# Two counting sorts in a graph network kernel: high one-hots kept in SBUF from the histogram on, chunks ranked in groups of two instead of four and three

## The chip, the cores and the metric

The kernel runs on one core of one Trainium2 chip. The metric is the time of one execution on the device in microseconds (us), the median of several runs. A core has TensorE (PE, matmuls; PEld is its weight load), VectorE (DVE), ScalarE (ACT), GpSimd (POOL), SyncE (SP) and 16 DMA engines. Each engine works through its own list of instructions and waits for the others on semaphores.

## What is computed

Four graph layers run one after another over 50,000 nodes with 64 features and 50,000 edges (src, dst). The change concerns none of their formulas, only how the edges are put in order by node, which all the sums over edges rest on:

```python
edge_index = jnp.stack([src, dst])
x = _layernorm(x + _L0_gnn_ref(x, edge_index, edge_attr_64, ...))      # edge messages, mean by src, MLP
x = _layernorm(x + _L1_gnn_ref(x, edge_index, edge_attr_2, ...))       # spline convolution, max by dst, twice
x = _layernorm(x + _L2_gnn_ref(x, edge_weight, manifold_weights, src, dst))  # ten weighted sums by dst
x = _layernorm(x + _L3_gnn_ref(x, edge_index))                         # normalised sum by src
```

In the first layer the message of an edge is `relu(concat(x[dst], edge_attr_64) @ W1a + b1a)` and is summed over the edges with the same src. Such a sum is made over edges that lie sorted by node, so the kernel first finds the place of every edge in the order by src and in the order by dst.

## The kernel before

Edges are padded to NP = 50,176 and lie as 392 chunks (CO) of 128 edges, one edge of a chunk to a partition. `sort_by` is a counting sort and runs twice: `bysrc` (first sort) and `bydst` (second sort, `messages=True`). A key k is split into a high digit k // 392 (128 values, HI) and a low digit k % 392 (392 values, LO). For a chunk VectorE makes two one-hot matrices in float16 by comparing an iota with the digit: `oh_hi` (128 edges x 128) and `oh_lo` (128 edges x 392). Their product over the edges is a 128 x 392 table of counts by node.

Histogram: `hist_step` in a loop over pairs of steps. A step is 14 chunks (UN); 28 steps (NU) cover all. VectorE writes both one-hots of a chunk into one of seven slots (lines 471 to 482), TensorE adds their product to the PSUM tile `pC` (line 673). Then VectorE turns the counts into the first place of each node.

Ranking: `sort_step` again over 28 steps, two steps to a pass of the loop (`two_steps`; VectorE has the first two steps and the last two outside its loop, the other engines the first two). A step's 14 chunks are worked in four groups q of 4, 3, 4 and 3 chunks (`GROUPS`; `FIRST` is the first chunk of each). The one-hots are made anew, into slots that two groups share in turn. For a group, in the order of each engine's code:

- VectorE (lines 529 to 565): one-hots of the next group (472, 474), then for each chunk of this group a comparison of its keys with the keys of the chunks before it in the group (535; it is (k + 1) * 128 columns wide for the k-th chunk of the group) and a product that picks the looked-up place (541). Each writes a sum through an accumulator read. At a step's end the two are added to the positions (562).
- TensorE (lines 685 to 714): transposes of the high one-hots into `pH` (693), transposes of the spread keys into `pK` (697), the table's update in `pC` (702), then for each chunk a lookup, transposed high one-hot times table, into one of two PSUM banks `pL` (708). A lookup waits for VectorE's pick of two chunks before (`s_rank`).
- ScalarE (lines 605 to 627): copies `pH` to `hiT` (622), which the lookups wait for (`s_hT`), copies `pC` to `tab` (626) for the next group's lookups, and spreads the keys of the next group, `keyB` (612).

Beside the first sort GpSimd gathers 392 times 128 rows of x (line 313). Beside the second the first layer's messages are made: TensorE transposes their inputs (`message_columns`, 648, two parts of 4 and 3) and multiplies (`message_product`, 655 and 658), ScalarE copies (`message_part` 585, `hidden` 590 to 593), and GpSimd scatters 7 blocks of messages (427) and, while ranking, 14 blocks of records (434) a step. Half of the messages fall in the histogram, half in the ranking. `hidden` waits until the scatter of two messages before has landed (`m_sc`), and GpSimd's records wait for a step's positions (`s_pos`). Sorts and later phases are separated by a barrier of all engines (`end_phase`).

Of the kernel before, what the change touches and what calls it, by code (L numbers as in the profile page):

```python
# [4 lines left out]
F32 = mybir.dt.float32  # L5
# [7 lines left out]
P = 128  # L13
# [21 lines left out]
G = 4  # L35
GROUPS = (4, 3, 4, 3)
FIRST = {-2: -7, -1: -3, 0: 0, 1: 4, 2: 7, 3: 11, 4: 14}
# [49 lines left out]
def program(nc, A, out):  # L87
# [48 lines left out]
    with ctx:  # L136
# [179 lines left out]
        def sort_by(name, key_i, pos_i, last, last_f, count, messages=False):  # L316

            with ExitStack() as c:
# [7 lines left out]
                oh_hi = cs("oh_hi", [P, 2 * G, HI], F16)  # L326
                oh_lo = cs("oh_lo", [P, 2 * G, LO], F16)
# [9 lines left out]
                junk = cs("junk", [P, 2, 2 * G, G * P])  # L337
# [14 lines left out]
                if messages:  # L352
# [4 lines left out]
                    pT = ps("m_pT", [P, G * P], F32, c)  # L357
# [12 lines left out]
                PARTS = ((0, G), (G, T - G))  # L370

                with nc.Block(no_gpsimd_drain=True) as block:
# [75 lines left out]
                    def _(dve):  # L448
# [22 lines left out]
                        def onehots(n, k, s):  # L471
                            v.tensor_scalar(oh_hi[:, k, :], iota_lo[:, 0:HI], hi_f[:, bass.ds(n, 1)], None,
                                            ALU.is_equal).then_inc(s, 1)
                            v.tensor_scalar(oh_lo[:, k, :], iota_lo[:, :], lo_f[:, bass.ds(n, 1)], None,
                                            ALU.is_equal).then_inc(s, 1)

                        def hist_step(i):
                            for k in range(2 * UN):
                                n = i * 2 * UN + k
                                ge(dve, s_cnt, n - T + 1)  # L480
                                onehots(n, k % T, s_oh)
# [47 lines left out]
                        def group(j, q):  # L529
                            p = q % 2  # L530
                            for k in range(GROUPS[q]):
                                r = FIRST[q] + k
                                n = j * UN + r
                                dve.wait_ge(s_T, 2 * (4 * j + q) + 2)
# [10 lines left out]
                        def group_onehots(j, q):  # L545
                            ge(dve, s_upd, 4 * j + q - 1)
                            ge(dve, s_rank, j * UN + FIRST[q - 1])
                            ge(dve, s_eq, j * UN + FIRST[q - 1])
                            for k in range(GROUPS[q]):
                                onehots(j * UN + FIRST[q] + k, (q % 2) * G + k, s_oh2)  # L550

                        def sort_step(j, more=True):
                            for q in range(4):

                                if q < 3:
# [19 lines left out]
                    def _(act):  # L575
# [29 lines left out]
                        def sort_step(i, u):  # L605
                            j, m = 2 * i + u, NU + 2 * i + u
                            for q in range(4):
                                g, p = 4 * j + q, q % 2
# [6 lines left out]
                                if messages:  # L615
                                    if q == 0:
                                        hidden(m - 1, 1 - u, NU // 2 + i - (1 - u))
                                    elif q < 3:
                                        message_part(m, u, q - 1)
# [16 lines left out]
                    def _(pe):  # L636
                        t = nc.tensor

                        t.matmul(pC[:, :], zero16[:, 0:HI], iota_lo[:, :], start=True, stop=False)

# [20 lines left out]
                        def hist_step(i):  # L661
                            for u in range(2):
                                for k in range(UN):
# [9 lines left out]
                                    t.matmul(pC[:, :], oh_hi[:, k % T, :], oh_lo[:, k % T, :], start=False,  # L673
# [9 lines left out]
                        def sort_step(i, u):  # L683
                            j = 2 * i + u
                            for q in range(4):
                                g, p = 4 * j + q, q % 2
                                n0 = j * UN + FIRST[q]
                                pe.wait_ge(s_oh2, 2 * (j * UN + FIRST[q + 1]))
# [3 lines left out]
                                for k in range(GROUPS[q]):  # L692
                                    x = t.transpose(pH[:, p, k, :], oh_hi[:, p * G + k, :], ident16[:, :])
# [7 lines left out]
                                for k in range(GROUPS[q]):  # L701
                                    x = t.matmul(pC[:, :], oh_hi[:, p * G + k, :], oh_lo[:, p * G + k, :],
# [1564 lines left out]
```

## Time and profile before

| | us |
|---|---|
| median of 3 runs (12166.71 to 12178.72) | 12170.47 |
| the profiled execution, its own time | 12178.12 |
| its span, first to last instruction | 12176.3 |
| first sort: histogram, from 27 to 206 | 179 |
| first sort: ranking, from about 212 to 848 | 636 |
| second sort: histogram, from 860 to 1109 | 249 |
| second sort: ranking, from 1119 to 1838; GpSimd's last scatter ends at 1895 | 719 |

Over the whole span VectorE is busy 66%, GpSimd 63%, TensorE 39%, ScalarE 21%. The two sorts fill the first 1,900 us, about a sixth; the spline convolution and its passes follow until about 5,600 us, then the ten rounds of sums, bound by GpSimd's gathers and VectorE. Idle time is put down to what ended it; "issue" means that the engine waited for nothing that the profile shows. Register, wait and branch instructions are not counted as busy.

### The profile page before, as it was taken

To read this page: it belongs to the slowest core of one execution; us is meant where nothing else is said; L and a number is where in the kernel's file an instruction comes from. 1 tells how busy PE (TensorE), PEld (TensorE's weight loads), DVE (VectorE), ACT (ScalarE), POOL (GpSimd) and SP (SyncE) were. 2 spreads that over 40 slices of the span, in tenths; PEclk is the share of its full clock that TensorE was granted. 3 is DMA by queue.
4 is the path that set the end of the run, shared out by engine and by line. 5 is a ranking of instruction groups with operands and counts; after the bars stand their busy time and mean duration, and the time that the engine had idled before them with its cause. 6 is when DMAs were issued, how large, how long until landed. Compare 5 with 4: busy or idle time off the path is not lost. (4 is left out here: it accounts for less than half of the span.)

```text
span 12176.3 us, 99611 instructions
## 1 busy us (share of the span) xinstructions
PE 4699.5 (39%) x20741; PEld 3101.0 (25%) x20741; DVE 8071.4 (66%) x18864; ACT 2558.9 (21%) x5491; POOL 7717.4 (63%) x8043
## 2 busy tenths in 40 slices
PE   6778881688998788773000000000000000000000
PEld 2345441574555655562000000000000000000000
DVE  8887775456774377677666767667676766655548
ACT  0222322122222222232111111111111111111331
POOL 6517771565775277704766767667676776767665
PEclk9998885568998799986555555555555555555555
DMA  2202114343112511063122222222222222333223
GB/s 92 86 19 59 29 27 86 94 91 46 26 26 61 108 25 25 25 157 85 53 49 49 52 49 52 49 49 52 49 52 49 51 49 52 77 91 101 70 81 120
DMA packets 914081, 749.18 MB, mean 62 GB/s; under 512 B 683659, under 2 KB 686860, under 8 KB 913612
## 3 DMA queue, kind: packets, MB, share of 16 engines
q1 hardware_dynamic: 652844, 486.95, 14.0%
q0 software_dynamic: 257152, 259.02, 12.3%
q14 instruction: 314, 2.57, 0.1%
q10 hardware_dynamic: 3744, 0.19, 0.0%
q8 instruction: 27, 0.44, 0.0%
HBM read 391.39 MB, written 354.17 MB: 61 GB/s over the span
## 5 line engine op out<-in xcount | busy, mean ns | idle before, releaser
L313 POOL DMA_INDIRECT round_g<-h_tab,round_ix x3920 | 3698.7, 944 | 1888.7 <-issue 1702.6
L2126 PE MATMUL round_pC<-round_sc,round_A 128*128 128x64 f32 x560 | 184.6, 426 | 4842.5 <-DVE round_sc L2198 4842.5
L1835 PE MATMUL conv_pU<-spl,conv_zT 128*128 128x320 f32 (+2 forms) x4704 | 1541.3, 457 | 52.3 <-DVE conv_cmb L1955 50.2
L2126 PEld LDWEIGHTS round_pC<-round_sc,round_A 128*128 128x128 f32 x560 | 140.1, 311 | 4887.1 <-issue 4887.1
L2195 DVE TENSOR_TENSOR round_msg<-round_g,round_pW 128x896 f32<-128x896 f32 x280 | 471.3, 1683 | 1054.7 <-DMA round_g<-h_tab,round_ix 1054.7
L1835 PEld LDWEIGHTS conv_pU<-spl,conv_zT 128*128 128x128 f32 (+2 forms) x4704 | 826.8, 196 | 463.3 <-issue 247.2
L1792 POOL DMA_INDIRECT mx_n<-conv_rows,conv_nx x784 | 769.0, 981 | 264.3 <-issue 237.7
L427 POOL DMA_INDIRECT r_rows<-m_rr,pos_src x392 | 389.6, 994 | 450.6 <-ACT m_rr L593 330.0
L1785 POOL DMA_INDIRECT conv_g<-y_rows,conv_ix x392 | 390.5, 996 | 409.4 <-DMA conv_ix<-src_d 267.8
L2140 ACT ACTIVATE round_pF<-round_same 128x896 f32<-128x896 f32 x281 | 259.1, 922 | 1847.4 <-DVE round_sc L2198 1835.8
L1879 ACT ACTIVATE conv_zT<-conv_pZ 128x256 f32<-128x256 f32 x784 | 299.3, 382 | 1448.3 <-PE conv_pZ L1825 1448.0
L2198 DVE TENSOR_TENSOR_SCAN round_sc<-round_pF,round_msg 128x896 f32<-128x896 f32 x280 | 566.6, 2023 | 10.4
L1955 DVE TENSOR_TENSOR conv_cmb<-conv_pU,conv_co 128x320 f32<-128x320 f32 x784 | 377.7, 482 | 278.8 <-PE conv_pU L1835 278.2
L1942 DVE TENSOR_TENSOR conv_z<-conv_g,conv_co 128x448 f32<-128x448 f32 x560 | 343.8, 615 | 324.9 <-DMA conv_g<-x_rows,conv_ix 142.8
L1964 DVE TENSOR_REDUCE conv_msg<-conv_cmb 128x64 f32<-128x320 f32 x784 | 535.6, 695 | 0.0
L1785 POOL DMA_INDIRECT conv_g<-x_rows,conv_ix x392 | 388.6, 991 | 211.1 <-issue 116.7
L313 POOL DMA_INDIRECT n_net_ga<-sum_s,n_net_ix x392 | 389.1, 993 | 198.9 <-issue 121.0
L2209 DVE TENSOR_REDUCE round_st<-round_sq 128x14 f32<-128x896 f32 x280 | 304.0, 1086 | 307.6 <-ACT round_sq L2153 307.6
L1825 PE MATMUL conv_pZ<-ident,conv_z 128*128 128x128 f32 (+1 forms) x2352 | 420.4, 289 | 226.2 <-DVE conv_z L1942 127.0
L313 POOL DMA_INDIRECT bysrc_gx<-in_x,dst_i x392 | 383.3, 978 | 153.6 <-issue 124.2
L2207 DVE TENSOR_TENSOR round_fx<-round_sc,round_fx 128x896 f32<-128x896 f32 x280 | 470.4, 1680 | 9.6
L313 POOL DMA_INDIRECT n_z_ga<-z_rows,n_z_ix x392 | 369.8, 943 | 166.0 <-issue 129.4
(375 smaller groups left out, 14188.1 us busy)
## 6 DMA issues: line engine op xcount, KB each, us to landing
h_tab<-round_rows SPq DMA_DIRECT2D x280, 448.0 KB, 2.6
round_g<-h_tab,round_ix POOLq DMA_INDIRECT x3920
mx_n<-bysrc_empty SPq DMA_DIRECT2D x56, 448.0 KB
n_conv_ga<-mx_n SPq DMA_DIRECT2D x56, 448.0 KB, 3.7
pair_sums<-sum_rows SPq DMA_DIRECT2D x28, 896.0 KB, 3.7
sum_g<-r_rows SPq DMA_DIRECT2D x28, 462.0 KB, 3.9
x_rows<-n_net_o SPq DMA_DIRECT2D x28, 455.0 KB, 3.4
xd_rows<-bysrc_gx SPq DMA_DIRECT2D x28, 448.0 KB, 2.5
```

Of the source, the lines that this page charges most:

```text
L313: pool.indirect_dma_start(out=dst[:, t, :], out_offset=None, in_=table, in_offset=bass.IndirectOffsetOnAxis(ap=idx[:, t:t + 1], axis=0)).t ...
L427: pool.indirect_dma_start(out=r_rows[:, :], out_offset=bass.IndirectOffsetOnAxis(ap=pos_src[:, m * T + t:m * T + t + 1], axis=0), in_=rr[m ...
L1785: pool.indirect_dma_start(out=g[b % 2][:, t - b * T, :], out_offset=None, in_=table, in_offset=bass.IndirectOffsetOnAxis(ap=ix[:, t:t + 1] ...
L1792: pool.indirect_dma_start(out=into[:, :], out_offset=bass.IndirectOffsetOnAxis(ap=nx[:, t:t + 1], axis=0), in_=rows[b % 2][:, t - b * T, : ...
L1825: x = t_.transpose(pZ[par][0:w, k, :], zr[:, t, k * P:k * P + w], ident[:, :])
L1835: x = t_.matmul(pU[par].rearrange("p j o -> p (j o)"), zT[par][0:w, k, :], splw[0:w, k, :], start=(k == 0), stop=(k == 2))
L1942: v.tensor_tensor(z[u][:, :, k, :], g[u][:, :, 0:D], co1[:, bass.ds((2 * i + u) * T, T), k:k + 1].to_broadcast([P, T, D]), ALU.mult).then_ ...
L1955: v.tensor_tensor(cmb[par][:, :, :], pU[par][:, :, :], co2[:, bass.ds(n, 1), :].rearrange("p a j -> p j a").to_broadcast([P, KS, D]), ALU. ...
L1964: v.tensor_reduce(by_t(msg[u])[:, t, :], cmb[par].rearrange("p j o -> p o j"), AX.X, ALU.add).then_inc(s_cred, 1)
L2195: v.tensor_tensor(by_t(msg[u]), g[u][:, :, :], cols(at(pW, k), D), ALU.mult).then_inc(s_mul, 1)
L2198: v.tensor_tensor_scan(sc[u][:, :], pF[:, 0:TR * D], msg[u][:, :], 0.0, op0=ALU.mult, op1=ALU.add).then_inc(s_scan, 1)
L2207: v.tensor_tensor(fx[u][:, 0:TR, :], by_t(sc[u]), fx[u][:, 0:TR, :], ALU.add).then_inc(s_fix, 1)
```

## The change

All high one-hots of a sort are written once, in the histogram, into a tile with a place for each of the 392 chunks (100 KB a partition), and the ranking reads them from there. Their address now depends on the loop's counter on VectorE and TensorE. The ranking makes only the low one-hots. A step's 14 chunks are worked in eight groups, six of two chunks and two of one, so that the comparisons (now line 537) are at most 256 columns wide; `junk` (their output) is narrower. The waits and slots of the groups follow the new counts. The message work is spread anew over the groups: the transposes in groups 0 and 3 (before 0 and 1), their copies in 2 and 5 (before 1 and 2), the product after group 6, the last but one (before after group 3, the last). `MT` keeps the parts of the message transposes at 4 and 3.

```diff
-G = 4
-GROUPS = (4, 3, 4, 3)
-FIRST = {-2: -7, -1: -3, 0: 0, 1: 4, 2: 7, 3: 11, 4: 14}
+G = 2
+GROUPS = (2, 2, 2, 2, 2, 2, 1, 1)
+NG = len(GROUPS)
+FIRST = {-2: -2, -1: -1, 0: 0, 1: 2, 2: 4, 3: 6, 4: 8, 5: 10, 6: 12, 7: 13, 8: 14}
+MT = 4
...
-                oh_hi = cs("oh_hi", [P, 2 * G, HI], F16)
-                oh_lo = cs("oh_lo", [P, 2 * G, LO], F16)
+                oh_hi = cs("oh_hi", [P, CO, HI], F16)
+                oh_lo = cs("oh_lo", [P, T, LO], F16)
...
-                        def onehots(n, k, s):
-                            v.tensor_scalar(oh_hi[:, k, :], iota_lo[:, 0:HI], hi_f[:, bass.ds(n, 1)], None,
-                                            ALU.is_equal).then_inc(s, 1)
+                        def onehot_lo(n, k, s):
                             v.tensor_scalar(oh_lo[:, k, :], iota_lo[:, :], lo_f[:, bass.ds(n, 1)], None,
                                             ALU.is_equal).then_inc(s, 1)
...
                                 ge(dve, s_cnt, n - T + 1)
-                                onehots(n, k % T, s_oh)
+                                v.tensor_scalar(oh_hi[:, bass.ds(n, 1), :].rearrange("p a h -> p (a h)"), iota_lo[:, 0:HI],
+                                                hi_f[:, bass.ds(n, 1)], None, ALU.is_equal).then_inc(s_oh, 1)
+                                onehot_lo(n, k % T, s_oh)
...
                         def group_onehots(j, q):
-                            ge(dve, s_upd, 4 * j + q - 1)
+                            ge(dve, s_upd, NG * j + q - 1)
                             ge(dve, s_rank, j * UN + FIRST[q - 1])
                             ge(dve, s_eq, j * UN + FIRST[q - 1])
                             for k in range(GROUPS[q]):
-                                onehots(j * UN + FIRST[q] + k, (q % 2) * G + k, s_oh2)
+                                onehot_lo(j * UN + FIRST[q] + k, (q % 2) * G + k, s_oh2)
...
-                                    elif q < 3:
-                                        message_part(m, u, q - 1)
+                                    elif q in (2, 5):
+                                        message_part(m, u, q // 3)
...
+                        def hi_of(n):
+                            return oh_hi[:, bass.ds(n, 1), :].rearrange("p a h -> p (a h)")
...
-                                    t.matmul(pC[:, :], oh_hi[:, k % T, :], oh_lo[:, k % T, :], start=False,
+                                    t.matmul(pC[:, :], hi_of(n), oh_lo[:, k % T, :], start=False,
...
-                                pe.wait_ge(s_oh2, 2 * (j * UN + FIRST[q + 1]))
+                                pe.wait_ge(s_oh2, j * UN + FIRST[q + 1])
...
-                                    x = t.transpose(pH[:, p, k, :], oh_hi[:, p * G + k, :], ident16[:, :])
+                                    x = t.transpose(pH[:, p, k, :], hi_of(n0 + k), ident16[:, :])
...
-                                    x = t.matmul(pC[:, :], oh_hi[:, p * G + k, :], oh_lo[:, p * G + k, :],
+                                    x = t.matmul(pC[:, :], hi_of(n0 + k), oh_lo[:, p * G + k, :],
...
-                                    if q < 2:
-                                        message_columns(NU + j, u, NU // 2 + i, q)
-                                    if q == 3:
+                                    if q in (0, 3):
+                                        message_columns(NU + j, u, NU // 2 + i, q // 3)
+                                    if q == 6:
                                         message_product(NU + j, u)
```

On VectorE, in the ranking loop of the first sort, one group of three with the one-hots of the group of four ahead of it stood like this (of the four pairs of one-hots, all alike, the last is shown, and of the three chunks of the group two):

```order
L472 ISA
L472 TENSOR_SCALAR bysrc_oh_hi<-iota_lo,bysrc_hi_f 128x128
L474 REGISTER_ALU
L474 TENSOR_SCALAR bysrc_oh_lo<-iota_lo,bysrc_lo_f 128x392
L534 ISA
L535 REGISTER_ALU
L535 SCALAR_TENSOR_TENSOR bysrc_junk,bysrc_rank<-bysrc_pK,bysrc_key_f,before 128x128
L541 SCALAR_TENSOR_TENSOR bysrc_junk,bysrc_rank<-bysrc_pL,bysrc_oh_lo 128x392
L535 REGISTER_ALU
L535 SCALAR_TENSOR_TENSOR bysrc_junk,bysrc_rank<-bysrc_pK,bysrc_key_f,before 128x256
L541 SCALAR_TENSOR_TENSOR bysrc_junk,bysrc_rank<-bysrc_pL,bysrc_oh_lo 128x392
```

Now a group of two with the one-hots of the group of two ahead of it is:

```order
L49 REGISTER_ALU
L474 ISA
L474 TENSOR_SCALAR bysrc_oh_lo<-iota_lo,bysrc_lo_f 128x392
L474 ISA
L474 TENSOR_SCALAR bysrc_oh_lo<-iota_lo,bysrc_lo_f 128x392
L536 ISA
L537 REGISTER_ALU
L537 SCALAR_TENSOR_TENSOR bysrc_junk,bysrc_rank<-bysrc_pK,bysrc_key_f,before 128x128
L543 SCALAR_TENSOR_TENSOR bysrc_junk,bysrc_rank<-bysrc_pL,bysrc_oh_lo 128x392
L537 REGISTER_ALU
L537 SCALAR_TENSOR_TENSOR bysrc_junk,bysrc_rank<-bysrc_pK,bysrc_key_f,before 128x256
L543 SCALAR_TENSOR_TENSOR bysrc_junk,bysrc_rank<-bysrc_pL,bysrc_oh_lo 128x392
```

The high one-hot is gone and the wider comparisons with it; VectorE's loop is 181 rows of the order long instead of 222, and its head stands 48 rows earlier on VectorE (26 instructions, with waits and register settings that the order leaves out). On TensorE, in the same loop, a group of three was:

```order
L688 ISA
L693 MATMUL bysrc_pH<-ident,bysrc_oh_hi 128x128 x3
L695 REGISTER_ALU
L697 MATMUL bysrc_pK<-ident,bysrc_keyB 128x128 x3
L702 MATMUL bysrc_pC<-bysrc_oh_lo,bysrc_oh_hi 128x392 x3
L47 REGISTER_ALU
L708 MATMUL bysrc_pL<-bysrc_tab,bysrc_hiT 128x392 x2
```

and a group of two is now:

```order
L693 REGISTER_ALU
L698 ISA
L698 MATMUL bysrc_pH<-ident,bysrc_oh_hi 128x128
L698 ISA
L698 MATMUL bysrc_pH<-ident,bysrc_oh_hi 128x128
L700 REGISTER_ALU
L702 MATMUL bysrc_pK<-ident,bysrc_keyB 128x128 x2
L707 MATMUL bysrc_pC<-bysrc_oh_lo,bysrc_oh_hi 128x392 x2
L713 MATMUL bysrc_pL<-bysrc_tab,bysrc_hiT 128x392 x2
```

Each high transpose has a register instruction of its own ahead of it, and the lookups follow after two updates instead of three or four.

## Rows read from the trace of the kernel before

**Rows 1.** Windows by stage: us, busy by engine with counts, granted clock, DMA share, GB/s

```profile
27.00:206.00 179.00, 138.68 (x394) 38.10 (x394) 171.30 (x797) 1.91 (x2) 133.88 (x131) 0.93 0.31 98
726.00:728.00 2.00, 2.00 (x4) 0.94 (x4) 1.67 (x9) 0.00 (x0) 0.00 (x0) 0.50 0.00 0
215.00:848.00 633.00, 482.30 (x1960) 241.45 (x1960) 540.93 (x2374) 168.93 (x335) 242.59 (x255) 0.94 0.17 56
1119.00:1838.00 719.00, 617.60 (x2598) 347.30 (x2598) 550.46 (x2373) 212.84 (x472) 536.98 (x550) 0.89 0.12 28
```

**Rows 2.** Waits, 215 to 848: who waited for whom, total us, times, longest

```profile
DVE bysrc_oh_hi L472 <- issue: 51.3, 59, 4.7
DVE bysrc_oh_lo L474 <- issue: 17.1, 11, 2.0
```

**Rows 3.** Timeline, VectorE: start, duration, instruction, idle before it and its end

```profile
703.38 0.56 DVE L541 SCALAR_TENSOR_TENSOR bysrc_junk<-bysrc_pL,bysrc_oh_lo 128x392 f32<-128x392 f32 x1
...
704.15 0.26 DVE L472 TENSOR_SCALAR bysrc_oh_hi<-iota_lo,bysrc_hi_f 128x128 f16<-128x128 f16 x1 [0.20 <-issue]
704.32 0.32 DVE L474 TENSOR_SCALAR bysrc_oh_lo<-iota_lo,bysrc_lo_f 128x392 f16<-128x392 f16 x1
704.55 0.25 DVE L472 TENSOR_SCALAR bysrc_oh_hi<-iota_lo,bysrc_hi_f 128x128 f16<-128x128 f16 x1
...
722.12 0.25 DVE L472 TENSOR_SCALAR bysrc_oh_hi<-iota_lo,bysrc_hi_f 128x128 f16<-128x128 f16 x1 [3.54 <-issue]
```

**Rows 4.** Waits, 855 to 1900 (second sort): GpSimd's, then ScalarE's

```profile
POOL rec_d L434 <- DVEq L564: 15.0, 1, 15.0
...
ACT m_rr L590 <- DMA r_rows<-m_rr,pos_src: 327.1, 47, 9.8
```

**Rows 5.** Instruction queue (packets, MB): 60 to 200, 676.5 to 767.5, 7640 to 8676

```profile
q14 instruction: 2, 0.02, 0.0%
...
q14 instruction: 10, 0.08, 0.3%
...
q14 instruction: 23, 0.19, 0.1%
```

**Rows 6.** Groups by form, 215 to 848: count, busy us, mean ns, idle before

```profile
L535 DVE SCALAR_TENSOR_TENSOR bysrc_junk<-bysrc_pK,bysrc_key_f,before 128x512 f32<-128x512 f32 x56 | 41.7, 746 | 0.0
L535 DVE SCALAR_TENSOR_TENSOR bysrc_junk<-bysrc_pK,bysrc_key_f,before 128x128 f32<-128x128 f32 x112 | 38.3, 342 | 0.4 <-PE bysrc_pK L697 0.4
```

**Rows 7.** Timeline of one group of four: TensorE, then ScalarE's copy

```profile
707.39 0.39 PE L693 MATMUL bysrc_pH<-ident,bysrc_oh_hi 128*128 128x128 f16 x4
707.61 0.60 PE L697 MATMUL bysrc_pK<-ident,bysrc_keyB 128*128 128x128 f32 x4
708.05 0.83 PE L702 MATMUL bysrc_pC<-bysrc_oh_lo,bysrc_oh_hi 128*128 128x392 f16 x4
708.98 1.58 PE L708 MATMUL bysrc_pL<-bysrc_tab,bysrc_hiT 128*128 128x392 f32 x4
...
708.25 0.60 ACT L622 ACTIVATE bysrc_hiT<-bysrc_pH 128x512 f32<-128x512 f16 x1 [3.46 <-PE bysrc_pK L697]
```

**Rows 8.** Groups by form, 215 to 848, ScalarE

```profile
L626 ACT ACTIVATE bysrc_tab<-bysrc_pC 128x392 f32<-128x392 f32 x112 | 55.7, 497 | 5.6 <-PE bysrc_pC L702 3.2
...
L622 ACT ACTIVATE bysrc_hiT<-bysrc_pH 128x384 f32<-128x384 f16 x56 | 27.4, 490 | 272.8 <-PE bysrc_pK L697 272.8
```

**Rows 9.** VectorE's fused register instructions: count, ns min/median/max, first and last start

```profile
L472 DVEq FUSED_REGOPS  x354: 53/57/71, 45.3 to 199.8; - x177
...
L83 DVEq FUSED_REGOPS  x139: 62/74/86, 44.6 to 5523.8; - x139
```

**Rows 10.** Groups by form, 1200 to 1800 (second sort, 23 steps)

```profile
L434 POOL DMA_INDIRECT rec_d<-rec,pos_dst x315 | 307.7, 977 | 96.0 <-issue 96.0
...
L658 PE MATMUL m_pU<-W1a,m_ht 128*128 128x64 f32 x322 | 55.5, 343 | 0.0
...
L655 PE MATMUL m_pU<-b1a_rows,ones_row 1*128 1x448 f32 x46 | 23.5, 590 | 0.0
```

More of the change, by code:

```diff
@@ L336, in sort_by @@
                 keyB = cs("keyB", [P, 2, G, P])
-                junk = cs("junk", [P, 2, 2 * G, G * P])
+                junk = cs("junk", [P, 2, 2 * G, LO])
                 rank = cs("rank", [P, 2, UN])
@@ L356, in sort_by @@
                     rec, attr, wght = sb("rec", [P, CO, 5], F32, c), sb("rec_attr", [P, CO, 2], F32, c), sb("rec_weight", [P, CO], F32, c)
-                    pT = ps("m_pT", [P, G * P], F32, c)
+                    pT = ps("m_pT", [P, MT * P], F32, c)
                     pU = ps("m_pU", [P, 8, D], F32, c)
@@ L368, in sort_by @@
                     x_g = sem2("x_gathered", keep=True)
-                PARTS = ((0, G), (G, T - G))
+                PARTS = ((0, MT), (MT, T - MT))
                 with nc.Block(no_gpsimd_drain=True) as block:
@@ L533, in group @@
                                 n = j * UN + r
-                                dve.wait_ge(s_T, 2 * (4 * j + q) + 2)
+                                dve.wait_ge(s_T, 2 * (NG * j + q) + 2)
                                 v.scalar_tensor_tensor(out=junk[:, 0, p * G + k, 0:(k + 1) * P],
@@ L549, in group_onehots @@
                             for k in range(GROUPS[q]):
-                                onehots(j * UN + FIRST[q] + k, (q % 2) * G + k, s_oh2)
+                                onehot_lo(j * UN + FIRST[q] + k, (q % 2) * G + k, s_oh2)
                         def sort_step(j, more=True):
-                            for q in range(4):
-                                if q < 3:
+                            for q in range(NG):
+                                if q < NG - 1:
                                     group_onehots(j, q + 1)
@@ L606, in sort_step @@
                             j, m = 2 * i + u, NU + 2 * i + u
-                            for q in range(4):
-                                g, p = 4 * j + q, q % 2
+                            for q in range(NG):
+                                g, p = NG * j + q, q % 2
                                 n0 = j * UN + FIRST[q]
@@ L684, in sort_step @@
                             j = 2 * i + u
-                            for q in range(4):
-                                g, p = 4 * j + q, q % 2
+                            for q in range(NG):
+                                g, p = NG * j + q, q % 2
                                 n0 = j * UN + FIRST[q]
-                                pe.wait_ge(s_oh2, 2 * (j * UN + FIRST[q + 1]))
+                                pe.wait_ge(s_oh2, j * UN + FIRST[q + 1])
                                 ge(pe, s_hT, g - 1)
```

## The prediction

> **What bounds the kernel now.** The windows by stage come first, since the change touches only the two sorts. In the histogram of the first sort VectorE is busy 171 of 179 us, in its ranking part 541 of 633 us, TensorE 482; in the ranking part of the second sort VectorE is busy 550 of 719 us [rows 1]. So the first sort is VectorE's. The 633 us are 28 steps of 14 chunks, 22.6 us each: 19.3 busy, 3.3 idle. The waits say what the idle is: 51.3 us before high one-hots in 59 pieces, the longest 4.7, and 17.1 us before low ones in 11 pieces, all on "issue", no engine being waited for [rows 2]. The timeline shows where: 3.54 us ahead of the first one-hot of a pass of the loop (a pass is two steps) [rows 3]. There are 11 such jumps back; their first pieces sum to 41.5 (the 51.3 less 48 short ones of 0.2), their second ones to 17.1: 58.6 us in all, 5.3 a jump. The rest, 33.5 us, is 1.2 a step: 0.2 at each of four group starts [rows 3] and 0.4 around the positions.
>
> The second sort is GpSimd's. Its scatters take 0.977 us and 0.30 between (96.0 us over 315) [rows 10], and it waits once, 15.0 us, for the first positions; ScalarE meanwhile waits 327 us for its scatters [rows 4]. 21 scatters a step are 26.8 us, while the sort took 25.7 by running two steps ahead of GpSimd. What VectorE saves there brings nothing; only the first step, before those 15 us, is on the path.
>
> **Why a jump back costs 5.3 us.** In two passes the instruction queue moves 10 packets (0.08 MB, so 8 KB each), in 140 us of histogram only 2, though that loop jumps back too; in one pass of the rounds it moves 23 [rows 5]. The sort's loop is 295 instructions on VectorE (222 in the order, plus 56 accumulator reads and 17 waits), the histogram's 120. With blocks of 128 instructions all three fit. The second stall stands before the fourth one-hot, 9 instructions in, so the loop has 9 instructions in its first block, then 128, 128 and 30: four blocks, and the next one fetched ahead, five. The rounds' loop is 1,547 on VectorE (13 blocks and one ahead) and 907 on GpSimd (8 and one): 14 and 9 are the 23. Nothing is left for ScalarE's loop there, 338 instructions, which is three blocks and one ahead. So, an estimate from these counts: four blocks stay, five do not. The new loop has 261 instructions and starts 26 earlier in VectorE's stream, so 35 before a block's end: 35, 128, 98, three blocks and one ahead. **I take it that the stall goes**, in both sorts.
>
> The Trainium skill speaks against it ("Runtime: NRT & Kernel Launch", Instruction fetch mechanics): most engines have 512 instructions of memory in two blocks of 256, and a taken branch out of them waits for a fetch. By blocks of 256 a loop of 261 touches two blocks and wants a third, and the stall would stay; the packets here are half that size [rows 5].
>
> **The first sort, ranking part.** *VectorE.* 14 high one-hots a step go. One takes 0.26, but the next instruction starts 0.17 later [rows 3]: 14 x 0.17 = 2.4 us. The comparisons are as wide as their place in the group: 342 ns at 128 columns, 746 at 512, 135 ns a step between [rows 6]. Before: 4 x 0.342 + 4 x 0.478 + 4 x 0.612 + 2 x 0.746 = 7.2 us; now 8 x 0.342 + 6 x 0.478 = 5.6: 1.6 less. Busy 19.3 - 2.4 - 1.6 = 15.3. Group starts double, 8 x 0.2 + 0.4 = 2.0 idle: **17.3 us a step**.
>
> *TensorE.* It does the same matmuls, but the handoff to ScalarE comes eight times, not four. One group of four [rows 7]: high transposes from 707.39 (0.055 each), key transposes from 707.61 (0.11 each), table updates from 708.05, ScalarE's copy of the transposes from 708.25, 0.60 long, the first lookup at 708.98; four records, two lookups, are 1.58, so 0.79 each. From first update to first lookup 0.20 + 0.60 + 0.13 = 0.93 pass, of which the updates fill 0.66. The copy is 0.60 at 512 columns and 0.49 at 384 [rows 8], so 0.38 and 0.27 at 256 and 128 by its slope, and the gap 0.71 and 0.60. A group of two: 0.11 + 0.22 + 0.71 + 1.58 = 2.62; of one: 0.055 + 0.11 + 0.60 + 0.79 = 1.56. A step: 6 x 2.62 + 2 x 1.56 = **18.8 us**, more than VectorE's 17.3. **TensorE becomes the bound**, so part of VectorE's saving is lost.
>
> Does the coupling cost more? A group's lookups need the ranks of the one before: VectorE ends these about 0.8 after their lookups (a product of 0.56 [rows 3] and two signals), the next lookup starts 1.04 after: hidden. The low one-hots of the next group are ready about 1.5 after, needed at 2.62, or at 1.56 behind a group of one: just in time. ScalarE, per group, has the copy, the table's copy of 0.50 [rows 8] and the spread keys, about 1.3 of 2.62 and 1.1 of 1.56. Each high transpose now has a register instruction ahead of it, as its address depends on the loop. Such fused ones take 57 ns for three registers and 74 (up to 86) on VectorE's queue [rows 9]. Hidden behind the lookups they cost nothing; exposed, 14 x 0.074 = 1.0 us a step. Bounds 18.8 and 19.8; I take 19.2, nearer to hidden, since TensorE's queue works ahead during a lookup. The clock: it is 0.50 in 2 us right after a stall and 0.94 over the part [rows 1]; with no stall it should stay at 1.00.
>
> 28 x (22.6 - 19.2) = **95 us less** (bounds 78 and 106).
>
> **The histogram, first sort.** Same one-hots, but the high one's address now moves with the loop: VectorE's fused register instruction, 57 ns, sets six registers instead of three. By the longer ones' 74 to 86 ns [rows 9] that is 17 to 29 more, over 392 chunks 7 to 11 us, if the queue sets the pace, and nothing if not. A chunk takes 0.43 us, while its two one-hots would need 0.40 (0.17 + 0.23) [rows 3], so the queue does set it. I take **10 us more**, bounds 0 and 20. TensorE's new register instructions hide: it is idle for 40 of the 179 us.
>
> **The second sort.** In the histogram GpSimd's scatters set the pace: 0. In the first ranking step TensorE also has seven message transposes and a product: (55.5 + 23.5) / 23 = 3.4 us [rows 10], and 1.2; 18.8 + 4.6 = 23.4, as much as VectorE's step of before. The product moves ahead of the last group: I take **2 us more**, bounds -3 and +5. After that GpSimd waits for nobody as long as a step stays under 26.8.
>
> **Sum.** -95 + 10 + 2 = -83. The profiled execution, 12178.1 with a span of 12176.3, would be 12095; it lies 8 us above the median of 12170.5, so the forecast is **12088**.
>
> **Rivals.** *The stall stays*: the memory holds fewer blocks than I count, or the page's blocks are right. Then a pass is 2 x 19.2, and TensorE stands still about 3.5 of the 5.3 (VectorE has 0.2 a group to spare) and loses about 1.6 in the slow clock behind it: 43.5 against 45.4, which is 12 x 1.9, plus 4 steps outside the loop at 1.4: 28 us, less 12: 16 less, **12154**. Speaks for it: the new loop is longer than two blocks; against: ScalarE's loop in the rounds. *TensorE's handoff is dearer* than read, 0.15 us a group on top: 8 x 28 x 0.15 = 34 less gain, **12122**. For it: all of the group's small waits are read off groups of three and four. *The second sort turns slower* and the kernel with it: TensorE there has 15.7 + 1.2 + 3.4 = 20.3 us of matmuls a step at full clock and 3.1 of gaps. At the granted 0.89 of now [rows 1] that is 25.9, under GpSimd's 26.8. At 0.70 it is 32.1, 5.3 over, 150 us, **12238**. It decides at 0.76, where the step is 29.8 and the 83 us are used up. For it: TensorE waits for ScalarE, which waits for scatters, and after idle time the clock was seen at 0.50; against: whenever it waits there is slack to lose. A dearer handoff and a kept stall together would be 12188, the same as before within what can be told.
>
> **Chances.** Forecast as worked out (12065 to 12110) 0.60; dearer handoff (12110 to 12142) 0.20; stall stays 0.13; slower 0.07. 0.2% of this kernel is 24 us, about what a measurement tells from no change. Faster by more than that: 0.80 and a little of the stall's case, 0.82; within it 0.11; slower 0.07. The range takes the forecast's bounds and the dearer handoff and leaves out the slower cases and half of the kept stall: 12060 to 12152.
>
> **What would show it.** In the ranking part of the first sort: no "issue" idle over 1 us before a one-hot, no packets of the instruction queue per pass; 19.2 us a step; TensorE's wait for VectorE's ranks (134 us before) nearly gone, a wait of 0.3 to 0.4 for ScalarE's copy at each group; VectorE waiting for lookups. The second sort as long as before, with GpSimd's single wait near 15. The histogram of the first near 190 us. It is wrong if the stalls are there, if a two-chunk group takes clearly more than 2.62 us, or if GpSimd waits in the second sort.

## The result, and the profile after

| us | before | after |
|---|---|---|
| median | 12170.27 | 12052.77 (12038.91 to 12059.85, 4 runs) |
| ratio, 95% interval | | 0.9900 (0.9888 to 0.9913) |
| profiled execution: span | 12176.3 | 12051.7 |
| first sort: histogram ends | 206.3 | 206.0 |
| first sort: ranking part | 641.9 | 521.9 |
| second sort, from there to GpSimd's last scatter | 1046.1 | 1042.7 |
| all that follows | 10282.0 | 10281.1 |

The kernel is 117.5 us faster, 1.0%; forecast were 83. The time is below the forecast and 7 us below the range. "Ranking part" runs, here and below, from the start of VectorE's copy of the finished counts to the start of its last write of positions. By the spans 124.6 us went, of which the ranking part gave 120.0, the second sort 3.4, the histogram 0.3 and the rest 0.9. So the gain lies where it was looked for.

The windows by stage (us, busy by engine with counts, granted clock, DMA share, GB/s), which answer to [rows 1]:

```profile
27.00:206.00 179.00, 138.72 (x394) 38.30 (x394) 171.16 (x796) 1.70 (x2) 134.11 (x131) 0.91 0.32 98
211.00:727.00 516.00, 472.81 (x1962) 235.69 (x1960) 448.99 (x1993) 238.11 (x671) 244.02 (x258) 0.99 0.22 68
997.00:1717.00 720.00, 601.28 (x2604) 335.35 (x2604) 460.76 (x1988) 280.10 (x808) 536.94 (x554) 0.90 0.12 28
```

The histogram is the same to a few tenths. In the ranking part VectorE is busy 449 us instead of 541, and its idle time has fallen from about 92 us to 67. TensorE does the same work, is now busy longer than VectorE, and its granted clock rose from 0.94 to 0.99. 516 us over 28 steps are 18.4 a step.

The waits of the ranking part (211 to 727), which answer to [rows 2]:

```profile
ACT bysrc_hiT L624 <- PE bysrc_pK L702: 452.7, 224, 180.2
PEld bysrc_pL L713 <- ACT bysrc_hiT L624: 119.4, 219, 0.6
...
DVE bysrc_oh_lo L474 <- issue: 29.7, 145, 0.5
...
DVE bysrc_oh_lo L474 <- DVEq L78: 11.9, 17, 1.0
...
DVE bysrc_oh_lo L474 <- PE bysrc_pC L707: 6.9, 11, 1.0
DVE bysrc_junk L543 <- PE bysrc_pL L713: 6.8, 24, 1.8
```

The idle stretches of up to 4.7 us before a one-hot are gone: the longest on "issue" is 0.5, and 29.7 over 145 is the 0.2 at a group's start. What is left at each of the eleven jumps back is 0.99 us, which the view puts down to VectorE's own queue (L78, the longest 1.0) or to a table update. TensorE waits 119.4 us at 219 groups for ScalarE's copy. But VectorE waits only 6.8 us for lookups, so it does not simply stand behind TensorE.

The timeline of a group, from a stretch in which GpSimd has done its gathers (the last ends at 536.7): TensorE with ScalarE's copy, then VectorE (start, duration, instruction, idle before it).

```profile
604.66 1.58 PE L713 MATMUL bysrc_pL<-bysrc_tab,bysrc_hiT 128*128 128x392 f32 x4
606.08 0.28 PE L698 MATMUL bysrc_pH<-ident,bysrc_oh_hi 128*128 128x128 f16 x2
606.19 0.39 PE L702 MATMUL bysrc_pK<-ident,bysrc_keyB 128*128 128x128 f32 x2
606.41 0.49 PE L707 MATMUL bysrc_pC<-bysrc_oh_lo,bysrc_oh_hi 128*128 128x392 f16 x2
...
606.62 0.38 ACT L624 ACTIVATE bysrc_hiT<-bysrc_pH 128x256 f32<-128x256 f16 x1 [1.26 <-PE bysrc_pK L702]
...
607.05 1.58 PE L713 MATMUL bysrc_pL<-bysrc_tab,bysrc_hiT 128*128 128x392 f32 x4
```

```profile
604.92 0.55 DVE L474 TENSOR_SCALAR bysrc_oh_lo<-iota_lo,bysrc_lo_f 128x392 f16<-128x392 f16 x2 [0.20 <-issue]
605.38 0.34 DVE L537 SCALAR_TENSOR_TENSOR bysrc_junk<-bysrc_pK,bysrc_key_f,before 128x128 f32<-128x128 f32 x1
...
606.54 0.56 DVE L543 SCALAR_TENSOR_TENSOR bysrc_junk<-bysrc_pL,bysrc_oh_lo 128x392 f32<-128x392 f32 x1
...
607.32 0.56 DVE L474 TENSOR_SCALAR bysrc_oh_lo<-iota_lo,bysrc_lo_f 128x392 f16<-128x392 f16 x2 [0.20 <-issue]
```

From one group's first lookup to the next's TensorE takes 607.05 - 604.66 = 2.39 us; from one group's low one-hots to the next's VectorE takes 607.32 - 604.92 = 2.40, and in these its only idle time is the 0.20 at the start. The two engines go in step, and neither waits long for the other.

Beside a gather the two low one-hots of a group can take 503.27 - 502.69 = 0.58 us instead of 605.38 - 604.92 = 0.46, and such a group takes 2.50 us:

```profile
502.09 0.94 POOL L315 DMA_INDIRECT bysrc_gx<-in_x,dst_i  x1 [0.30 <-issue]
...
502.69 0.65 DVE L474 TENSOR_SCALAR bysrc_oh_lo<-iota_lo,bysrc_lo_f 128x392 f16<-128x392 f16 x2 [0.20 <-issue]
503.27 0.34 DVE L537 SCALAR_TENSOR_TENSOR bysrc_junk<-bysrc_pK,bysrc_key_f,before 128x128 f32<-128x128 f32 x1
```

Eight steps beside the gathers and eight behind them (windows as above) are 147.3 and 144.4 us, 18.4 and 18.05 a step:

```profile
363.10:510.40 147.30, 135.35 (x562) 67.44 (x560) 128.32 (x569) 68.07 (x192) 110.19 (x117) 1.00 0.34 108
565.60:710.00 144.40, 133.23 (x562) 66.84 (x560) 125.67 (x568) 68.09 (x192) 0.00 (x0) 1.00 0.00 0
```

The instruction queue (packets, MB): 300 to 700 before, the same stretch after, and one pass of the rounds after, 7515 to 8551. The last answers to the third of [rows 5].

```profile
q14 instruction: 45, 0.37, 0.3%
```

```profile
q14 instruction: 2, 0.02, 0.0%
...
q14 instruction: 28, 0.23, 0.1%
```

The fetches of the loop are gone from the sort. In the rounds a pass fetches 28 packets instead of 23; all that follows the sorts did not become longer by more than runs differ (10281.1 against 10282.0).

### The profile page after: what moved, and what is told of

Read it like the earlier page. It is cut to its first block and busy times, and to the rows that moved or that the text cites. A ratio compares the mean times of both kernels' runs of the same rounds, so it can differ in the third digit from the quotient of the medians.

```text
span 12051.7 us, 102675 instructions
## 1 busy us (share of the span) xinstructions
PE 4687.5 (39%) x20741; PEld 3092.3 (26%) x20741; DVE 7889.2 (65%) x18080; ACT 2695.3 (22%) x6163; POOL 7717.0 (64%) x8043
```

## The experiments

| kernel | ranking part | histogram ends | median | ratio to before, 95% |
|---|---|---|---|---|
| e1_pad33 | 606.8 | 206.4 | 12150.85 | 0.9967 (0.9956 to 0.9978) |
| e2_pad20 | 522.7 | 206.4 | 12069.31 | 0.9899 (0.9881 to 0.9917) |
| e3_before_pad12 | 587.7 | 206.2 | 12137.98 | 0.9954 (0.9936 to 0.9971) |
| e4_early_copy | 510.7 | 206.1 | 12059.96 | 0.9888 (0.9870 to 0.9906) |
| e5_high_kept | 528.7 | 206.7 | 12066.15 | 0.9907 (0.9879 to 0.9936) |
| e6_groups_of_two | 572.1 | 206.6 | 12101.65 | 0.9939 (0.9917 to 0.9962) |
| e7_vector_more | 549.2 | 206.4 | 12090.15 | 0.9927 (0.9898 to 0.9956) |
| e8_tensor_more | 550.3 | 206.3 | 12078.88 | 0.9918 (0.9889 to 0.9947) |
| e9_four_pairs | 508.3 | 196.4 | 12037.09 | 0.9885 (0.9869 to 0.9902) |
| e10_four_pairs_early_copy | 468.8 | 206.4 | 11999.37 | 0.9852 (0.9835 to 0.9868) |
| e11_after_again | 521.0 | 206.4 | 12053.28 | 0.9900 (0.9883 to 0.9916) |
| e12_gathers_later | 523.9 | 196.9 | 12049.72 | 0.9895 (0.9879 to 0.9912) |

The runs were made on four chips, and the ratio is to the kernel before on the same chip; medians of different chips are not to be held against each other. The time after the sorts differs by 21 us from run to run (10279 to 10300), so effects inside the sorts are read from the stages of the trace: the ranking part of the changed kernel came out at 521.9 and at 521.0 in two runs, on different chips.

**Is the stall a matter of where the loop lies?** The theory counts blocks of 128 instructions, of which four stay and five don't. The rival is that the stall came with the high one-hots or the loop's length. Three kernels move the loop's head by instructions that stand ahead of it and run once. e2 and e1 do it to the changed kernel, with 20 and with 33:

```diff
                         group_onehots(0, 0)
+                        if not messages:
+                            for _ in range(20):     # e2; e1: range(33)
+                                dve.sem_inc(s_pad, 1)
                         steps(dve, two_steps, NU // 2 - 1)
```

> The changed kernel with 33 small semaphore increments on VectorE ahead of the first sort's ranking loop, so that its loop of 261 instructions starts 2 before a block's end instead of 35 and touches four blocks of 128. Block theory: the stalls of 5 us a jump come back, 12 times; VectorE waits 60 us on issue before one-hots, the first sort's ranking takes 540 to 580 us instead of 516, the whole 12053 becomes 12080 to 12115. Rival (the stall depends on the loop's length alone, 295 against 261): no stall, 12055 with the 2 us of the increments.

> The same with 20 increments: the loop starts 15 before a block's end, three blocks as in the changed kernel. Block theory: no stall, 12055. A theory by which any shift or the increments themselves cost the time: as much slower as the run with 33.

e3 does it to the kernel before, with 12:

```diff
+                        if not messages:
+                            for _ in range(12):
+                                dve.sem_inc(s_pad, 1)
                         steps(dve, two_steps, NU // 2 - 1)
```

> The kernel before with 12 increments ahead of the same loop and nothing else: its 295 instructions then start 3 into a block and touch three blocks instead of four. Block theory: the 58.6 us of stalls go, with some of the slow clock: first sort 575 to 580 us instead of 636, whole kernel 12105 to 12115, half of what the change brought. Rival by length alone: 12171, no difference.

VectorE's waits in the three (205 to 850), on issue and for lookups, first e1, whose instruction queue moves 47 packets from 300 to 700:

```profile
DVE bysrc_oh_lo L475 <- issue: 103.4, 141, 7.1
DVE bysrc_junk L544 <- PE bysrc_pL L717: 19.7, 53, 1.8
```

e2, with 2 packets:

```profile
DVE bysrc_oh_lo L475 <- issue: 31.7, 146, 2.1
...
DVE bysrc_junk L544 <- PE bysrc_pL L717: 7.0, 23, 1.8
```

e3, with 1:

```profile
DVE bysrc_oh_hi L473 <- issue: 11.1, 49, 1.4
```

Twelve instructions that do nothing took 54.2 us off the ranking part of the kernel before (641.9 to 587.7), and 13 more of them put 84.1 us back on the changed kernel's (522.7 to 606.8), with packets and stalls appearing and going together. The stall hangs on the position of the loop's head. Neither the high one-hots nor the length alone bring it: the old, longer loop runs without it, the new, shorter one with it. The Trainium skill ("Runtime: NRT & Kernel Launch", Instruction fetch mechanics) has blocks of 256 instructions, room for two of them, and the next one fetched while one is worked. If that next one always takes the place of the older, the loop of 295 in e3 would still stall, and it doesn't. But if two such blocks simply stay, that size fits all three trials as well: should the old head lie 9 instructions before the end of a block of 256, the loops of the kernel before and of e1 touch three such blocks, and those of the changed kernel, e2 and e3 two. What speaks for blocks of 128 is the queue, which moves 5 packets of 8 KB a pass [rows 5], an odd number. So these runs show that the place of the head decides; how large a block is they don't settle.

The price was less well known than the place: 54.2 / 11 = 4.9 us a jump in the old loop, 84.1 / 11 = 7.6 in the new one, more than was expected of e1. Of e1's 84.1 us, 103.4 - 31.7 = 71.7 are more idle time on issue and 19.7 - 7.0 = 12.7 longer waits for lookups, at a granted clock of 0.92 against e2's 0.99 (211 to 720). Why a stall is longer in the new loop stays open. e3's 587.7 is a little above the 575 to 580 expected.

**What is the rest of the gain?** e5 keeps the high one-hots and leaves the groups at 4, 3, 4 and 3; e6 makes groups of two and remakes the high one-hots. Neither stalls (1 packet from 300 to 700 in e6), so both are to be held against e3's 587.7.

```diff
-G = 2                                    # e5, on the changed kernel
-GROUPS = (2, 2, 2, 2, 2, 2, 1, 1)
+G = 4
+GROUPS = (4, 3, 4, 3)
...
-                                onehot_lo(j * UN + FIRST[q] + k, (q % 2) * G + k, s_oh2)   # e6
+                                onehots(j * UN + FIRST[q] + k, (q % 2) * G + k, s_oh2)
```

> One part alone: high one-hots kept from the histogram on, groups of 4, 3, 4, 3 as before (outputs of the comparisons share slots, to fit in SBUF). VectorE's loop of 239 instructions touches three blocks, so no stall. To be held against the kernel before with 12 increments, also without stall: first sort 587.7 us. If VectorE bounds it and a low one-hot alone costs the 0.23 of before: 28 x 14 x 0.17 = 66 less, 521; if a low one-hot with its own register instruction costs 0.285, as two of them take 0.57 in the changed kernel: 43 less, 545.

> The other part alone: groups of two, high one-hots made anew, with 12 increments so that the loop touches three blocks. VectorE theory: comparisons save 1.6 us a step and four more group starts of 0.28 cost 1.1: 14 us less than 587.7, 574. TensorE theory: four more handoffs show, 588 to 600.

Keeping the high one-hots is worth 59.0 us (587.7 to 528.7); groups of two alone 15.6 (to 572.1); groups of two on top of the kept one-hots 6.8 (528.7 to 521.9). In the other order the one-hots are worth 572.1 - 521.9 = 50.2. Two rows of e5, behind its last gather, show that a low one-hot without a high one ahead of it costs no more than before: four take 605.03 - 604.10 = 0.93 us, 0.23 each.

```profile
604.10 1.02 DVE L474 TENSOR_SCALAR bysrc_oh_lo<-iota_lo,bysrc_lo_f 128x392 f16<-128x392 f16 x4
605.03 0.34 DVE L537 SCALAR_TENSOR_TENSOR bysrc_junk<-bysrc_pK,bysrc_key_f,before 128x128 f32<-128x128 f32 x1
```

What is late in e5 is VectorE's pick, which TensorE waits for as in the kernel before (211 to 727):

```profile
PEld bysrc_pL L713 <- DVE bysrc_junk L543: 149.9, 178, 1.5
```

**Which engine sets the 18.4 us?** e7 gives VectorE one more one-hot of 128 columns a group, e8 gives TensorE four more transposes a group, behind the lookups; what they write is not used.

```diff
+                            if not messages:                                        # e7
+                                v.tensor_scalar(spare[:, q % 2, :], iota_lo[:, 0:HI], hi_f[:, bass.ds(j * UN + FIRST[q], 1)],
+                                                None, ALU.is_equal)
...
+                                if not messages:                                    # e8
+                                    for k in range(4):
+                                        t.transpose(pX[:, :], hi_of(n0), ident16[:, :])
```

> The changed kernel with one more one-hot of 128 columns on VectorE per group in the first sort, into a tile that nobody reads (and 20 increments to keep its loop in three blocks). It costs VectorE 0.17 to 0.2 us. VectorE theory: 28 x 8 x 0.18 = 40 us more, first sort 560 instead of 522. TensorE theory: VectorE has slack, under 10 more.

> The changed kernel with four more transposes of a high one-hot per group on TensorE in the first sort, into PSUM that nobody reads, behind the group's lookups: 0.055 to 0.1 us each, 0.22 to 0.4 a group. TensorE theory: 28 x 8 x 0.22 = 49 us more or up to 90. VectorE theory: only what passes TensorE's slack, under 25 more.

Both cost, and neither in full. e7's one-hots need 0.17 x 224 = 38 us and cost 26.5 (549.2 against e2's 522.7, as it has the same 20 instructions ahead); e8's transposes need 4 x 0.055 x 224 = 49 us (the 0.055 from [rows 7]) and cost 28.4. The remainders, 11.6 / 224 = 0.05 and 20.9 / 224 = 0.09 us, are about what each chain has to spare a group. That fits neither theory alone; it fits a near tie.

Then a shortening of one chain should gain little and of both much. e4 lets ScalarE's copy start behind the high transposes and not behind the key transposes; e9 gives the low one-hots four pairs of slots instead of two, so that VectorE doesn't wait at a group's start for its own last instruction; e10 does both.

```diff
-                                act.wait_ge(s_T, 2 * g + 2)          # e4, e10
+                                act.wait_ge(s_T, 2 * g + 1)
...
-                            ge(dve, s_upd, NG * j + q - 1)           # e9, e10
-                            ge(dve, s_rank, j * UN + FIRST[q - 1])
-                            ge(dve, s_eq, j * UN + FIRST[q - 1])
+                            ge(dve, s_upd, NG * j + q - 3)
+                            ge(dve, s_rank, j * UN + FIRST[q - 3])
+                            ge(dve, s_eq, j * UN + FIRST[q - 3])
...
-                                onehot_lo(j * UN + FIRST[q] + k, (q % 2) * G + k, s_oh2)
+                                onehot_lo(j * UN + FIRST[q] + k, (q % 4) * G + k, s_oh2)
```

> The changed kernel, with ScalarE's copy of the transposed high one-hots waiting for the high transposes only, not for the key transposes too. This takes about 0.25 us a group of two off TensorE's chain. If TensorE's chain bounds the first sort (as the prediction had it): 6 x 0.25 + 2 x 0.12 = 1.7 us a step, 45 us less, 12007. If VectorE bounds it: under 10 us less, 12045 to 12053.

> The changed kernel, in which the low one-hots of the sorts rotate through four pairs of slots instead of two, so that VectorE waits, before it writes a pair, for the group three earlier and no longer for the group that it has just finished. In the changed kernel's trace such a start costs about 0.20 us of idle time at each of the eight groups of a step, 8 x 0.20 x 28 = 45 us in the first sort. If VectorE alone set its ranking, the first sort would go from 521.9 us to about 477 us. If VectorE's chain and that of TensorE and ScalarE nearly tie, as the two runs with work added say (26 us more for 0.11 us more on the one, 28 us more for a few transposes on the other), VectorE gains only what separates them: 505 to 522 us, with a longer wait of VectorE for a lookup or for the key row in the place of the one removed. If TensorE's chain alone sets it: 522 us. Whole kernel 12035 to 12055 us by the tie.

> The kernel with four pairs of slots, and beside that ScalarE's copy of the transposed high one-hots waits for these alone and no longer for the key row behind them. Both chains are then shorter. By the tie the two changes bring more together than each alone: the first sort takes 475 to 500 us (the early copy alone brought 11 us, 521.9 to 510.7), the whole kernel about 12015 to 12035 us. If VectorE alone set it, this run would be no faster than the one with four pairs of slots; if TensorE's chain alone set it, it would come out at the 511 us of the early copy.

> The changed kernel itself once more, on the chip of the two runs before, as their measure: first sort 522 us, ratio to the kernel before 0.990 by either theory.

The copy alone brings 11.2 us (521.9 to 510.7), the slots alone 13.6 (to 508.3), both together 53.1 (to 468.8). That is twice the sum of the two, which a bound on one engine can't give, and more than the 22 to 47 us expected. The changed kernel ran beside e9 and e10 as e11. e10 is 53.9 us faster than that by the medians (12053.28 to 11999.37) and 1.5% faster than the kernel before: the best of all. From e9's waits and e10's (211 to 690) one reads how each takes the other's place:

```profile
ACT bysrc_hiT L624 <- PE bysrc_pK L702: 249.0, 215, 1.7
PEld bysrc_pL L713 <- ACT bysrc_hiT L624: 117.3, 215, 0.6
...
DVE bysrc_junk L543 <- PE bysrc_pL L713: 29.6, 128, 0.4
```

```profile
ACT bysrc_hiT L624 <- PE bysrc_pH L698: 344.6, 221, 180.0
...
PEld bysrc_pL L713 <- ACT bysrc_hiT L624: 67.3, 220, 0.4
PEld bysrc_pL L713 <- DVE bysrc_junk L543: 40.7, 122, 0.5
```

With four pairs alone VectorE's 29.7 us at group starts are gone, and 29.6 us of waiting for lookups stand in their place: now TensorE is late. Its step is 17.8 us there. With the early copy as well, TensorE's wait for the copy falls from 117.3 to 67.3, and the next late thing is VectorE's pick.

**What sets the pace of the histogram?** VectorE's register instruction did become longer there, 93 ns against 57 in [rows 9], yet the histogram ended at 206.0. The first row is that instruction; below it come low one-hots of VectorE and one gather of GpSimd, first of the changed kernel, then of e9 (timeline):

```profile
L481 DVEq FUSED_REGOPS  x355: 87/93/117, 45.1 to 199.8; - x178
```

```profile
149.85 0.31 DVE L474 TENSOR_SCALAR bysrc_oh_lo<-iota_lo,bysrc_lo_f 128x392 f16<-128x392 f16 x1
...
150.24 0.42 DVE L474 TENSOR_SCALAR bysrc_oh_lo<-iota_lo,bysrc_lo_f 128x392 f16<-128x392 f16 x1
...
150.74 0.31 DVE L474 TENSOR_SCALAR bysrc_oh_lo<-iota_lo,bysrc_lo_f 128x392 f16<-128x392 f16 x1
...
150.89 0.98 POOL L315 DMA_INDIRECT bysrc_gx<-in_x,dst_i  x1 [0.30 <-issue]
```

```profile
150.05 0.30 DVE L474 TENSOR_SCALAR bysrc_oh_lo<-iota_lo,bysrc_lo_f 128x392 f16<-128x392 f16 x1
...
150.44 0.30 DVE L474 TENSOR_SCALAR bysrc_oh_lo<-iota_lo,bysrc_lo_f 128x392 f16<-128x392 f16 x1
...
150.43 1.27 POOL L315 DMA_INDIRECT bysrc_gx<-in_x,dst_i  x1 [0.30 <-issue]
```

In the changed kernel these one-hots start 0.39 and 0.50 us apart, and a gather starts every 0.98 + 0.30 = 1.28 us, one in three chunks. In e9, whose histogram ended 10 us earlier, they start 0.39 apart and a gather takes 1.27. Both kernels know both rhythms: the changed one goes over to the second at 180 us, as the kernel before does, and e9 already at 62. So e12 takes the gathers out of the histogram and does them later:

```diff
                             pool.wait_ge(s_dst, 16)
+                            pool.wait_ge(s_st, 1)
                             for k in range(NU):
```

> The changed kernel, in which GpSimd begins its 392 gathers of the first sort when the histogram is done; nothing is left out. It asks what set the pace of the first sort's histogram. There two low one-hots in three take 0.31 us and the third 0.42, and a gather of GpSimd starts every 1.28 us, which is three chunks. If these gathers disturb VectorE, every chunk takes 0.39 us without them, and the histogram of 392 chunks is about 10 us or more shorter: ends near 196 us or earlier, against 206.0. If VectorE's queue sets the pace, as the prediction had it, it stays at 206. In both cases GpSimd has gathers until about 700 us instead of 536 beside the ranking part, which should stay at 522 us if they don't disturb that; if they do, by no more than they do already in 211 to 536, it is up to 10 us longer. Whole kernel 12040 to 12060 us by the one, 12053 to 12065 by the other.

The timeline of VectorE in e12 at the same place, and its windows:

```profile
150.11 0.33 DVE L475 TENSOR_SCALAR bysrc_oh_lo<-iota_lo,bysrc_lo_f 128x392 f16<-128x392 f16 x1
...
150.51 0.33 DVE L475 TENSOR_SCALAR bysrc_oh_lo<-iota_lo,bysrc_lo_f 128x392 f16<-128x392 f16 x1
```

```profile
27.00:196.00 169.00, 132.44 (x392) 37.76 (x392) 159.67 (x795) 1.70 (x2) 0.00 (x0) 0.96 0.02 5
211.00:720.00 509.00, 468.18 (x1944) 233.16 (x1944) 445.56 (x1972) 236.76 (x667) 364.75 (x385) 1.00 0.34 102
...
537.60:684.90 147.30, 135.37 (x562) 67.44 (x560) 128.33 (x568) 68.17 (x192) 109.89 (x118) 1.00 0.35 105
```

Without gathers every chunk takes 0.39 us and the histogram ends at 196.9, 9.1 us earlier; the ranking part, with 385 gathers beside it instead of 258, takes 523.9, 2 us more. Its eight steps from 537.6 on, now beside gathers, take 147.3 us, where the changed kernel's without took 144.4: gathers cost the ranking 0.36 us a step, too. It is the gathers that cost the 9 us, and VectorE's queue costs none that the chunks show. When VectorE gives way its low one-hot takes 0.42 instead of 0.31; when GpSimd does, the gather takes 1.27 instead of 0.98. The Trainium skill ("SBUF — State Buffer", SBUF: two separate sides) says that VectorE in some of its modes and GpSimd hold one pair of ports in turn, for a whole instruction, while the other waits. The rows fit that, in that one of the two is longer and never both; that it is this port no run here shows. By its ratio (0.9895) e12 can't be told from the changed kernel (0.9900). Why e9's histogram falls into the other rhythm so early stays open: its code there is the same, and e10, with the same tiles, ended at 206.4.

## Why the prediction was off, point by point

**The stall goes (58.6 us): right.** That the loop's place decides held in all three trials (e1 to e3), though they don't single out blocks of 128. The price was near: 54.2 us, 4.9 a jump where 5.3 were read. The rival in which it stays was mis-sized. Its working kept 28 of the 95 us, which prices the stall at 67; e1 put 84.1 back.

**"TensorE becomes the bound", 19.2 us a step: this step failed.** Measured are 18.4, and 0.8 x 28 = 22 us is the largest part of what was missed (the ranking part went by 120.0 instead of 95). Two things were wrong in it.

First, the size. A lookup was priced at 0.79, half of a record of 1.58. But that record's end overlaps what follows: after the same 1.58 the next transposes start 1.42 later (604.66 to 606.08), 0.71 a lookup. Copy to lookup is 0.05 and not 0.13. The register instructions ahead of the transposes, priced at up to 1.0 us a step, cost nothing in the same group, where the transposes take the 0.11 and 0.22 that were read. Sum: 1.42 + 0.11 + 0.22 + 0.21 + 0.38 + 0.05 = 2.39 against 2.62. A group of one is read off e9, where TensorE isn't held up by late one-hots; below it the same group of the changed kernel:

```profile
613.09 0.93 PE L713 MATMUL bysrc_pL<-bysrc_tab,bysrc_hiT 128*128 128x392 f32 x2 [0.20 <-ACT bysrc_hiT L624]
...
614.58 0.93 PE L713 MATMUL bysrc_pL<-bysrc_tab,bysrc_hiT 128*128 128x392 f32 x2 [0.20 <-ACT bysrc_hiT L624]
```

```profile
616.36 0.93 PE L713 MATMUL bysrc_pL<-bysrc_tab,bysrc_hiT 128*128 128x392 f32 x2 [0.20 <-ACT bysrc_hiT L624]
...
618.13 0.93 PE L713 MATMUL bysrc_pL<-bysrc_tab,bysrc_hiT 128*128 128x392 f32 x2 [0.20 <-ACT bysrc_hiT L624]
```

That is 1.49 us, so TensorE's own work is 6 x 2.39 + 2 x 1.49 = 17.3 a step and not 18.8. That the step came out at 18.4 all the same, within half a microsecond of 18.8, is chance: the matmuls were read too long, and waits that the sum didn't have, as at this group of one (1.77 instead of 1.49), made up for most of it.

Second, the bound: with TensorE at 2.39 and VectorE at 2.40 a group of two none is the bound alone (e7, e8, e4, e9, e10). VectorE's 17.3 a step was near in its terms; a low one-hot costs the 0.23 that it was read at. Of the 1.1 us between it and 18.4, 0.36 is what the gathers cost, which no term of the sum had. The rest is there without them too: 125.7 / 8 = 15.7 busy against 15.3, and 18.7 / 8 = 2.3 idle against 2.0, of which 0.3 are waits for lookups (an estimate from the eight steps from 565.6).

**The high one-hots, 14 x 0.17 x 28 = 67 us: near.** e5 gives 59.0.

**Narrow comparisons against double group starts: right in sign, small.** Worked out on VectorE they come to (1.6 - 0.8) x 28 = 22 us; alone they bring 15.6 (e6), on top of the kept one-hots 6.8, where a group of two takes TensorE as long as VectorE. So the name of the change has it in two halves of very unequal worth: the shorter loop that stands elsewhere about 54, the kept one-hots 59, the groups of two 7.

**The histogram, 10 us more: failed.** The register instruction is 36 ns longer, more than the 17 to 29 estimated, and costs nothing. "The queue does set it" was concluded from a chunk's mean of 0.43 against the 0.40 that its instructions need. The mean hid a pattern of 0.39, 0.39 and 0.50, and e12 shows that the 0.50 comes from GpSimd's gathers. The value measured, 0, was the lower bound given.

**The second sort, 2 us more: the sign was off.** It took 3.4 less, just outside the bounds of -3 and +5. But seven traces with this code of the second sort range from 1041.9 to 1049.3, and e3's, with the old one, is 1047.5, so not even the sign is settled. GpSimd's single wait for positions is 14.6 us, near the 15.0 of [rows 4], and it waits for no later step:

```profile
POOL rec_d L436 <- DVEq L566: 14.6, 1, 14.6
```

The granted clock there is 0.90 against 0.89 before, so the rival that needed it under 0.76 did not come about.

**The sum.** Forecast -95 + 10 + 2 = -83 with nothing elsewhere; measured in the spans -120.0 - 0.3 - 3.4 - 0.9 = -124.6. All three terms erred to the same side. **The range** began at 12060 because its lower end took TensorE's 18.8 as the least; the 0.79 under it was treated as read and carried no bound of its own. The dearer handoff that the range made room for went the wrong way.

## What to carry to other kernels

Price a matmul, or anything pipelined, from the start of one to the start of what follows it, not from a record's duration, and give such a reading a bound of its own. Read it where nothing else disturbs the engine, and count how often it stands so: a pair of one-hots beside a gather can be a quarter longer than one behind the gathers. Where two chains come out within a few per cent of each other, say that they tie: work added to either then costs part of itself, a cut in one gains little, and cuts in both gain more than their sum. Before a loop's body is cut to save a stall on "issue" at each jump back, look at the instruction queue's packets and move the loop's head by a dozen instructions: here that alone gave 54 of the ranking part's 120 us.

## What was not expected of the hardware

- The stall at a jump back comes and goes with the position of the loop's head: 20 instructions of padding cost nothing measurable (522.7 against 521.9), 33 cost 84.1 us, or 7.6 a jump, with 47 packets against 2. A jump back without a stall still shows 0.99 us of idle time.
- VectorE's low one-hot (0.31 or 0.42 us) and GpSimd's gather (0.98 or 1.27) keep one of two rhythms for over 100 us, and the time of the change decides what the histogram costs: with the same code in that stage it came at 180 us or at 62 (e9), 10 us apart at the end. In the ranking the same gathers cost 0.36 us a step.
- The rounds fetch 28 packets a pass instead of 23, and don't become longer by it beyond what runs differ: what the five more cost there, if anything, is hidden.
